# Attention inside a graph layer: row maxima 34 pieces ahead of the scores, and a shorter, spaced chain for the logarithm

### What is the reference?

```python
q = (x @ Wq + bq).reshape(B, S, NH, dh)      # S = 1250, NH = 8, dh = 64
k = (x @ Wk + bk).reshape(B, S, NH, dh)
v = (x @ Wv + bv).reshape(B, S, NH, dh)
scores = jnp.einsum('bqhd,bkhd->bhqk', q, k) / jnp.sqrt(jnp.float32(dh)).astype(x.dtype)
attn = jax.nn.softmax(scores, axis=-1)
ctx = jnp.einsum('bhqk,bkhd->bqhd', attn, v).reshape(B, S, D)
sa = ctx @ Wo + bo
```

### What does the change do?

`AHEAD` goes from 30 to 34: beside the value products stand 34 row pieces instead of 30, and the loop has 126. One Newton link is dropped (three are left of four exponentials: one of the maxima, two of Newton). In the loop VectorE begins a head's chain at step 6 instead of 11, ScalarE's exponentials stand at steps 8, 10 and 12 behind the row piece's exponential instead of at 12 to 15 ahead of it, GpSimd's parts at 9, 11 and 13 instead of 12 to 15, and the turn and the shift at step 15 instead of 17 and 18. For head 0 the turn and the shift come one value tile earlier. The masked product is unchanged.

```diff
-AHEAD = 30
+AHEAD = 34
+TURN = 15
...
-            return pieces[4 * t:4 * t + 4] if t < 5 else pieces[10 + 2 * t:12 + 2 * t]
+            return pieces[4 * t:4 * t + 4] if t < 7 else pieces[14 + 2 * t:16 + 2 * t]
...
         for t in range(T):
-            if t == T - 1:
+            if t == T - 2:
                 book_rows(("turn", 0))
...
-            if i % (2 * T) == 17 and i // (2 * T) + 1 < NH:
+            if i % (2 * T) == TURN and i // (2 * T) + 1 < NH:
                 book_rows(("turn", i // (2 * T) + 1))
...
# GpSimd
-                pool.wait_ge(s_lexp, 4 * h + k)
+                pool.wait_ge(s_lexp, 3 * h + k)
...
-                if k < 4:
+                if k < 3:
...
-                if h + 1 < NH and 12 <= j <= 15:
-                    row_sums(i, h + 1, j - 11)
+                if h + 1 < NH and j in (9, 11, 13):
+                    row_sums(i, h + 1, (j - 7) // 2)
...
# TensorE
-                if t == T - 1:
+                if t == T - 2:
                     turn(0)
...
-                    if i % (2 * T) == 17 and i // (2 * T) + 1 < NH:
+                    if i % (2 * T) == TURN and i // (2 * T) + 1 < NH:
                         turn(i // (2 * T) + 1)
...
# ScalarE
-                act.wait_ge(s_lse, 4 * h + k + 1)
+                act.wait_ge(s_lse, 3 * h + k + 1)
...
-                if 5 <= t <= 8:
+                if 5 <= t <= 7:
                     sums_exp(0, t - 5)
...
-                if 12 <= j <= 15 and h + 1 < NH:
-                    sums_exp(h + 1, j - 12)
                 if i:
                     for piece in rows_at(i - 1):
                         row_exps(*piece)
+                if j in (8, 10, 12) and h + 1 < NH:
+                    sums_exp(h + 1, j // 2 - 4)
...
# VectorE
-                if t == T - 1:
+                if t == T - 2:
                     shift(0)
...
-                if 4 <= t <= 8:
+                if 4 <= t <= 7:
                     row_sums(0, t - 4)
...
-                if j == 11 and h + 1 < NH:
+                if j == 6 and h + 1 < NH:
                     row_sums(h + 1, 0)
...
-                if j == 18 and h + 1 < NH:
+                if j == TURN and h + 1 < NH:
                     shift(h + 1)
```

More of the change, by code:

```diff
@@ L1753, in row_sums @@
                         dve.wait_ge(drained[s_], n + 1)
-                dve.wait_ge(s_lexp, 4 * h + k)
+                dve.wait_ge(s_lexp, 3 * h + k)
                 if k == 1:
```

### What does the profiler show before the change?

One profiled execution on the slowest core, in us unless ns is written; L12 is line 12 of the kernel. 1 busy time (PEld: TensorE's weight loads), 2 busy tenths in 40 slices (PEclk: granted clock), 3 DMA queues, 4 the chain that ended last, 5 costly groups with the idle time before them and its releaser, 6 DMA issues.

```text
span 1067.0 us, 14854 instructions
## 1 busy us (share of the span) xinstructions
PE 936.4 (88%) x5037; PEld 738.2 (69%) x5037; DVE 734.1 (69%) x1316; ACT 401.5 (38%) x734; POOL 366.7 (34%) x425
## 2 busy tenths in 40 slices
PE   2978999999999999799789798887988979976993
PEld 1735565566888887688678687786877868774771
DVE  7466877876226658622577798898888966763687
ACT  2201011011112220411556576765867636114550
POOL 4420000000310024133104775658557365105562
PEclk9989999999999999899999999999999999956996
DMA  7210000000110002459900113032130230624440
GB/s 241 79 39 1 1 1 0 1 1 1 40 40 1 1 1 79 146 171 324 256 2 2 48 45 81 7 80 51 43 81 7 85 107 9 258 75 128 133 156 16
DMA packets 24099, 75.72 MB, mean 71 GB/s; under 512 B 5165, under 2 KB 5173, under 8 KB 21732
## 3 DMA queue, kind: packets, MB, share of 16 engines
q1 hardware_dynamic: 18756, 61.02, 17.9%
q0 software_dynamic: 4080, 11.48, 3.5%
q10 hardware_dynamic: 1200, 2.40, 1.0%
HBM read 51.75 MB, written 22.62 MB: 70 GB/s over the span
## 4 chain that ended last, share of the span: by engine, by line
PE 67%; DVE 18%; ACT 6%; issue 4%; POOL 3%; DMA 1%; DVEq 0%; POOLq 0%; SPq 0%; ACTq 0%
PE psum L813 11%; PE psum L883 10%; PE psum L824 8%; PE psum L942 6%; PE psum L899 4%; PE psum L990 3%; PE psum L1011 3%; DVE pr_l L1807 3%; DVE piece_neg L1738 3%; PE psum L1012 3%; PE psum L1033 3%; PE psum L991 2%; PE psum L1158 2%; PE psum L1029 2%; ACT psum L1229 2%
## 5 line engine op out<-in xcount | busy, mean ns | idle before, releaser
L675 POOL CAST pr_h<-pr 128x626 fp32r<-128x626 f32 (+3 forms) x160 | 138.1, 867 | 156.3 <-ACT pr L1326 152.8
L1738 DVE TENSOR_REDUCE piece_neg<-psum 128x1 f32<-128x626 f32 (+3 forms) x160 | 127.7, 805 | 42.6 <-PE psum L991 41.8
L1807 DVE TENSOR_TENSOR pr_l<-pr,pr_h 128x626 fp32r<-128x626 f32 (+3 forms) x160 | 144.1, 905 | 15.0 <-POOL pr_h L675 14.6
L1326 ACT ACTIVATE pr<-psum 128x626 f32<-128x626 f32 (+3 forms) x160 | 110.9, 693 | 97.0 <-PE psum L1012 96.4
L1570 DVE TENSOR_SCALAR hot_src<-iota,edge_t 125x1280 bf16<-125x1280 f16 x177 | 101.1, 571 | 35.7 <-PE psum L883 18.5
L1229 ACT ACTIVATE psum<-psum,piece_neg 128x626 f32<-128x626 f32 (+3 forms) x160 | 119.9, 750 | 6.4 <-DVE piece_neg L1738 5.6
L883 PE MATMUL psum<-hot_src,hot_dst 125*128 125x512 bf16 x531 | 111.0, 351 | 8.6 <-DVE hot_dst L1572 8.6
L693 POOL CAST w_h<-stage 128x2048 fp32r<-128x2048 f32 x8 | 15.2, 1905 | 280.5 <-PE psum L813 227.9
L883 PEld LDWEIGHTS psum<-hot_src,hot_dst 125*128 125x128 bf16 x531 | 39.8, 98 | 76.3 <-DVE hot_dst L1572 51.5
L1033 PE MATMUL psum<-pr_l,val 128*64 128x314 f32 (+3 forms) x320 | 74.4, 314 | 6.7 <-DVE pr_l L1807 6.5
L990 PE MATMUL psum<-big 128*128 128x314 f32 (+1 forms) x200 | 64.5, 332 | 16.8 <-ACT psum L1229 11.3
(11 more groups left out here) (358 smaller groups left out, 2253.2 us busy)
## 6 DMA issues: line engine op xcount, KB each, us to landing
stage<-in_w_all SPq DMA_DIRECT2D x10, 1024.0 KB, 4.8
qk_dram<-big SPq DMA_DIRECT2D x32, 320.0 KB, 4.5
experts<-in_w_experts SPq DMA_DIRECT2D x8, 1024.0 KB, 8.6
big<-qk_dram SPq DMA_DIRECT2D x20, 320.0 KB, 8.0
stack_x<-qk_dram SPq DMA_DIRECT2D x12, 320.0 KB, 7.7
big<-qk_dram SPq DMA_DIRECT2D x5, 640.0 KB, 5.0
acc<-in_x SPq DMA_DIRECT2D x9, 256.0 KB, 4.9
x_dram<-acc SPq DMA_DIRECT2D x9, 256.0 KB
```

The lines of the kernel that those rows point to most:

```text
L675: pool.tensor_copy(pr_h[0:r, i % DEEP, 0:w], pr[0:r, i % DEEP, 0:w]).then_inc(s_phi, 1)
L1326: act.activation(pr[0:r, i % DEEP, 0:w], o_[0:r, at0:at1], ACT.Exp).then_inc(drained["S"], 1)
L1738: dve.tensor_reduce(piece_neg[0:rows(a), h % 2, a, c:c + 1], o_[0:rows(a), at0:at1], AX.X, ALU.max, negate=True) \
L1807: dve.tensor_tensor(pr_l[0:r, i % DEEP, 0:w], pr[0:r, i % DEEP, 0:w], pr_h[0:r, i % DEEP, 0:w].bitcast(F32), ALU.subtract).then_inc(s_plo, 1)
```

### What were the times without the change?

| what | value |
|---|---|
| median of three runs | 1074.65 us (1067.64, 1074.65, 1075.78) |
| the profiled execution, its own time | 1068.75 us |
| its span in the trace | 1067.0 us |
| busy: TensorE, VectorE, ScalarE, GpSimd | 936.4, 734.1, 401.5, 366.7 us |
| chain that ended last: TensorE, VectorE, ScalarE, GpSimd | 67%, 18%, 6%, 3% of the span |
| attention loop, first scores of head 0 to those of head 7 | 567.8 to about 872 us |

### Faster or slower?

The edit saved 0.52% of the run time.

| | before | changed |
|---|---|---|
| median, 11 runs each | 1069.53 us | 1065.69 us |
| lowest to highest | 1066.39 to 1076.42 us | 1061.77 to 1069.35 us |
| the profiled execution, its own time | 1068.75 us | 1065.69 us |
| its span in the trace | 1067.0 us | 1063.8 us |
| value stage in the trace | 59.3 us | 63.6 us |

The ratio is 0.9948, with a 95% interval of 0.9924 to 0.9971: faster by half a per cent. The ratios here are not the quotients of the medians: the two medians lie 3.8 us apart, which is 0.36%, and the ratio stands for 5.6 us. The first three runs of the kernel before had their median at 1074.65 us, above that of the eleven. "Value stage" runs from the first value tile's addition on VectorE to the first step's exponential, "loop" from there to the last step's exponential.

A forecast was written before the change was run, and what follows sets the result against it. TensorE and VectorE run almost level, so neither alone sets the pace; the gain lies in the 5.2 us a head of waits. 8 + 3 + 4 - 3 = 12 us off 1074.65 gives 1062.6 us, between 1052 and 1073.

The forecast's parts named there:

- The likeliest case: Whole kernel: faster by over 1%, chance 0.52, against 0.41 for within 1% and 0.07 for slower by over 1%.
- The step that failed: Four row pieces moved from loop to value products: as much work there as saved at the end, counted as zero.
- The head's edge: Between heads: first scores no longer wait for the masked product, 3 us; turned shift's buffer emptied a step earlier, 4 us.
- The chain: In the loop: a free step between links cuts TensorE's 14.7 us wait for a row buffer, taking back 8 us.
- VectorE's heap at step 15: Loop step 15: context sum of 0.87 us and masked product of 1.81 us together; 3 us given back over seven heads.
- the way to a slower kernel: Step 15's heap starves TensorE of maxima and low halves; seven heads lose about 1.5 us each: 1085 us; slower 0.07.

### Why was the prediction right in its time and wrong in its account?

The main cause, as the runs showed it: the change takes the making of the softmax's shift off the edge between two heads. With the turn and the shift put back to steps 17 and 18, and all else left as changed, the loop of the heads' steps took 338.65 us instead of 329.66, which is 9.0 of the 9.8 us by which it had become shorter, and the kernel took 1071.47 us instead of 1065.69. Against this, the four more row pieces (of the pass that finds maxima and sums ahead of time) made the stage of the value products, just ahead of the loop, 4.3 us longer. What else the change did to the loop comes to 0.8 us there (339.42 before, 338.65 with only the turn put back): the longer steps that came with the four pieces, and the chain spaced out, begun earlier and one link shorter.

The pieces alone were dearer than that: with nothing but 34 pieces ahead the kernel took 1079.84 us against 1069.12 before, 10.7 us more, of which about 6 are left when runs at an equal granted clock are compared (1080.86 against 1074.24 and 1075.24 us, all at 0.946). The chain's changes then took back 8.4 us (1079.84 to 1071.47) and the earlier turn 5.8. That the three add up to the whole proves nothing, since each kernel is measured against the last. At the full clock a head (mean of four) took 43.86 us with the pieces alone and 43.78 us with the chain's changes as well, so the 8.4 us hardly lie in the undisturbed steps.

I forecast 1062.6 us, within 1052 and 1073, and it was 1065.69. The direction and the range held. The size did not: 12 us forecast, and 3.8 us measured between the medians of eleven runs. That the time came within 3.1 us is in part luck: I started from 1074.65 us, the median of three runs, which was 5.1 us above that of eleven, and this made up for most of the 8.2 us by which I overrated the gain. The likeliest case, faster by over 1%, did not come.

- **The step that failed** was to count the four moved row pieces as zero, "as much work there as is saved at the end". The work is the same, the price is not. Beside the values a tile with two pieces lasts 3.9 us and one with four 6.75, because the third piece waits for a row buffer that VectorE and ScalarE empty one after the other. Two such tiles more are 2 x 2.85 = 5.7 us, and with the 34 pieces alone the value stage grew by just that, from 59.3 to 65.0 us. In the changed kernel it grew by 4.3, since there one tile ran at the higher clock. The loop did not repay it: with the pieces alone it grew too, by 7.2 us, at a mean granted clock of 0.96 instead of 0.99. About 5 to 7 us of that stand in steps at the lower clock, 3.0 us in step 7 of the heads, and the other steps were a little shorter.
- **The head's edge** (first scores no longer waiting for the masked product, 3 us, and the turn's buffer emptied earlier, 4 us) was right in place, and near in size: 7 us forecast together, less 3 for VectorE's work at step 15, so 4 net; measured were 5.8 us by the medians and 8.9 by the ratios. The buffer's waits didn't halve, they vanished (7.4 us to none).
- **The chain** was to give back 8 us: I held ScalarE's idle time before the links, 12.4 us, to be much of the 14.7 us in which TensorE waits for a row buffer. That link failed too. With one exponential less and nothing else changed, the idle time fell to 8.6 us and the wait for a row buffer stayed at 14.2. In the changed kernel the idle time halved, to 6.2 us, and that wait fell by 4.8 us, to 9.9, not by 8; which of the chain's other changes did it is not shown. The dropped link alone gained 3.0 us in the median; the steps beside it kept 2.13 and 2.15 us, and only 1.2 us are traced to it, as a shorter wait ahead of head 0's turn.
- **VectorE's heap at step 15**, context sum and masked product together, for which I gave back 3 us and which I also named as the way to a slower kernel, did not lengthen the steps beyond what the turn and the masked product cost anywhere: the two long steps are 3.0 and 3.5 us at 17 and 18, at 15 and 16, and at 16 and 17. What VectorE did lose stands at steps 7 to 9 of each head, 1.4 us: 0.6 of it came with the 34 pieces alone, and the part at 8 and 9 went when the chain's begin moved from step 6 to 8. TensorE's wait for the low halves rose from 6.2 to 17.7 us; 6.0 of that came with the earlier turn (11.7 us with the turn put back).

The whole change is hardly better than its smallest part: the dropped link alone measured 0.9963 (0.9933 to 0.9993) of the kernel before, all of it 0.9948 (0.9924 to 0.9971).

Open stays why TensorE fell to the lower clock more often with the 34 pieces alone. The free steps between links and the earlier begin were not run apart from each other. No run put the turn earlier with 30 pieces ahead, so whether the four pieces, which are the change's main cost, were needed at all is not shown: a chain one link shorter ends a step earlier in any case.

### What carries over to other kernels?

Work that is moved to another stage has to be priced by that stage's own pace: with two buffers the first two pieces were free of waits and the third paid a whole round of the other engines, so equal work cost 2.85 us a tile where TensorE's part of it was 1.2 us (eight matmuls of about 0.15 us). Where waits are short and many, ask what ends the step after the wait is gone: here 15.2 us of TensorE's waits went, for the row buffers and the shift, and 11.5 us came back as waits for VectorE's low halves. And before a combined change is kept, time its cheapest part alone.

### What did the runs show of the hardware?

In these traces operations of VectorE with two inputs and casts of GpSimd lengthen one another when they meet. The kernel before, timeline around one step 7:

```profile
758.98 0.71 POOL L622 CAST act_h<-context_f 64x624 fp32r<-64x624 f32 x1
759.11 1.25 DVE L1807 TENSOR_TENSOR pr_l<-pr,pr_h 128x626 fp32r<-128x626 f32 x1
...
759.76 1.17 POOL L675 CAST pr_h<-pr 128x626 fp32r<-128x626 f32 x1
...
760.99 0.80 DVE L1807 TENSOR_TENSOR pr_l<-pr,pr_h 128x626 fp32r<-128x626 f32 x1
```

Alone the low half takes 0.80 us and the cast 0.71; here 1.25 and 1.17. The ends nearly fit one holding the other up: 759.69 us, where the first cast ends, plus 0.80 is 760.49, and the low half ended at 760.36; that plus 0.71 is 761.07, and the second cast ended at 760.93. The Trainium skill, "SBUF — State Buffer", section "SBUF: two separate sides", says that VectorE with two SBUF inputs and GpSimd share a port pair as an exclusive lock, so that the one that comes later blocks, where GpSimd's operation reads SBUF too, as these casts do. The trace agrees within the 0.14 us by which the ends above differ. The same is the likely reason why the context sum, another operation with two inputs, went from a mean of 866 to 1104 ns though nobody changed it; it was not tried apart.

The spread between runs of one program goes in part with TensorE's clock: the changed kernel's runs go from 1061.77 us at a mean granted clock of 0.960 to 1069.35 us at 0.946. The runs with the turn put back don't order so, with 1070.92 us at 0.944 and 1074.47 us at 0.953. The transpose of head 0's shift and the value tile behind it, in the kernel before:

```profile
559.46:564.09 4.63, 4.63 (x15) 3.33 (x16) 2.08 (x3) 0.00 (x0) 0.00 (x0) 0.64 0.00 2
```

and in the changed kernel:

```profile
564.00:567.05 3.05, 3.05 (x15) 2.55 (x16) 2.08 (x3) 0.00 (x0) 0.00 (x0) 1.00 0.01 3
```

The same work took 4.63 us at a mean granted clock of 0.64, part of it at 1.2 GHz, and 3.05 us at 2.4 GHz. In both, TensorE had waited 2.5 us for VectorE just before. So a wait of that length can be followed by either level, and a difference of 1 or 2 us between two single profiles says little unless their clocks are compared.
